# One maximum instruction per chunk, a PSUM ring of two two-bank units and scores in five pieces, in a Perceiver block on eight cores

## The chip, the cores and the metric

One Trainium2 chip, eight NeuronCores. Every core runs the same program on two of the 16 batch elements and nothing passes between cores. The time is the device time of the slowest core, in microseconds (us); a profile is one execution, read on its slowest core.

## The reference, cut to what matters

```
x   : (16, 64, 128)    queries, 64 tokens for each batch element
ctx : (16, 1601, 128)  keys and values
x1 = x + Wo . softmax(q k^T / sqrt(8)) v       16 heads of width 8, q = LN(x) Wq, k = ctx Wk, v = ctx Wv
y1 = u + mamba2(LN(x1))                        a scan over 64 tokens, conv of 4 taps, 4 heads of 64
x3 = y1 + x1 + mlp(LN(y1))                     512 hidden
out = x3 + mixture of 8 experts (342 hidden) on LN(x3), the top 2 by distance
```

All of it is float32. The attention is exact enough for float32 because each key row is held as three bfloat16 terms (high, high, low) against query terms (high, low, high). The change touches the attention and what is loaded for it; the Mamba, MLP and expert stages keep their code.

## The kernel before, in words

On a core there are two batch elements (b) and four groups (g) of four heads, so SLOTS = 8 slots, s = 4b + g. A group is two pairs p of two heads; pair p of the key stack lies in partitions 64p and on, and the two heads of a pair share the 128 query columns (2 heads x 64 tokens).

Per slot:
- **Maxima**, units ("m", s, u): TensorE multiplies the query stack of one pair by a chunk of 401 keys (L530) into a one-bank unit of a ring of NRING = 3 PSUM banks, and VectorE reduces it to a maximum per query row (L1022). Four chunks by two pairs make 8 units a slot. After the last, L1027 makes the row maximum and it is split into two bfloat16 rows of shiftT (by VectorE at L961 and L963 for slots 0 and 1, by GpSimd at L415 and L418 for the others).
- **Turn**, ("t", s, 0): two matmuls (L536, L538) lay the shifted query stack as q_sc, which ScalarE copies (L831).
- **Scores**, ("S", s, r): keys in rows, queries in columns, 13 tiles of 128 keys in four rounds of 4, 4, 4 and 1 tiles, both pairs of a round into two banks; two such pairs of banks alternate (banks 3 to 6). ScalarE takes the exponential of a round in one instruction of 1024 columns (L842).
- **Sums**, ("P", s, r): probs times values, float32, four column groups of 32 (L626), into bank 7. After the last round ScalarE copies it to osum (L857).

The order of every engine's work is one list, `script()`, which each engine walks in the same order: TensorE issues everything in it, ScalarE and VectorE what they read. So a wait of TensorE holds all that stands behind it in the list. LEAD = 5 says how many units of maxima stand ahead of the slot whose scores are computed.

Ahead of the slots stands the preparation: ctx of batch 0 arrives in four chunks; for slot 0 a special key stack is made by the matmuls "g" (L578, weights wk0 already replicated), k_low on ScalarE (L800) and L953 on VectorE. The keys "K" (L589) of all groups are made once for each b, go to k_hi and k_full on ScalarE (L811), k_lo on GpSimd (L404), and from there by six transfers (L342, function `stack`) into k_stack, in which slots 1 to 7 find their rows. The values "v" (L488 to L490) are three bfloat16 matmuls a tile, with ctx_hi and ctx_lo made by ScalarE and GpSimd (L395, L431, L437). All transfers are issued by SyncE, in order.

At the end the units f, i, e and h divide the sums by the denominators, w multiplies by Wo, and L1046 adds x: x1, which starts the next stage. GpSimd between its shift steps splits the experts' weights into two bfloat16 parts (L423, L426, eight times) and makes the conv weights (L443).

The names and lines of the steps below:

```
            sp.dma_start(k_stack[at:at + PAIR, b, :, :], kind[half:half + 64, :])       # L342, 16 rows
            pe.wait_ge(s_stack[b], N_STACK)                     # before ("m", s, u), s > 0
            dve.tensor_reduce(half_max[:, a % 2, p, c:c + 1], o[:, 0:CH], AX.X, ALU.max)  # L1022
```

## Time and profile before

| what | value |
|---|---|
| median of 3 runs | 143.3 us (142.92 to 144.09) |
| profiled execution, span of its slowest core (core 1) | 132.1 us |
| spans of the eight cores | 127.1 to 132.1 us |
| TensorE busy | 114.7 us (87%) |
| VectorE busy | 79.8 us (60%) |
| ScalarE busy | 68.1 us (52%) |
| GpSimd busy | 55.7 us (42%) |
| x1 begins (L1046) | 94.27 us after the span's start |

The profiled execution's own device time is not listed beside its span. The span is from the first to the last instruction; a run's time also holds what lies before and after. The median less this span is 11.2 us. A busy TensorE is not TensorE at its peak: a matmul at half the clock is busy twice as long.

### The profile page before, as it was taken

How to read it: one execution, taken by the hardware profiler on the slowest of the kernel's cores; microseconds unless marked ns; L12 is line 12 of the kernel's file. 1: busy time of each engine (PE TensorE's matmuls, PEld its weight loads, DVE VectorE, ACT ScalarE, POOL GpSimd, SP SyncE). 2: the span in 40 equal slices, each digit the busy share in tenths (PEclk: the TensorE clock that was granted, in tenths of full speed). 3: DMA queues.
4: the chain of work that ended last, by engine and by line, in shares of the span. 5: the costliest groups of instructions: out<-in, count | busy, mean ns of one | idle time of the engine just before them, and what ended most of it. 6: DMA issues, size and time to landing. Idle time of an engine off the chain costs nothing.

```text
span 132.1 us, 3511 instructions; the slowest of 8 cores (127.1 to 132.1 us)
## 1 busy us (share of the span) xinstructions
PE 114.7 (87%) x1319; PEld 78.5 (59%) x1319; DVE 79.8 (60%) x195; ACT 68.1 (52%) x136; POOL 55.7 (42%) x73
## 2 busy tenths in 40 slices
PE   6499995485993799999999998999979889899992
PEld 4254354332242464576766565776869678699992
DVE  6214889913469776544869997085443441598782
ACT  3036993613451156366667688393147418276560
POOL 1450289701439109044090955999247450120000
PEclk9999999955559555558999999999999999999999
DMA  4894009999609999845500032121000000000000
GB/s 69 195 290 146 11 0 154 118 130 315 241 0 145 122 139 296 257 155 165 161 36 5 0 111 62 49 71 40 0 5 0 0 0 0 5 2 0 5 2 20
DMA packets 4872, 11.63 MB, mean 88 GB/s; under 512 B 734, under 2 KB 2150, under 8 KB 4742
## 3 DMA queue, kind: packets, MB, share of 16 engines
q1 hardware_dynamic: 4856, 11.41, 37.5%
q8 instruction: 11, 0.18, 0.6%
q14 instruction: 5, 0.04, 0.1%
HBM read 8.78 MB, written 0.07 MB: 67 GB/s over the span
## 4 chain that ended last, share of the span: by engine, by line
PE 68%; DVE 16%; issue 5%; DMA 4%; POOL 2%; ACT 2%; SPq 1%; DVEq 0%; POOLq 0%
PE ps L626 11%; PE ps L530 10%; PE ps L589 8%; PE ps L604 5%; PE ps L765 4%; PE ps L578 4%; DMA ctx_in<-in_ctx 4%; DVE half_max L1022 3%; DVE q_m L1005 3%; DVE shiftT L963 2%; PE ps L751 2%; PE ps L668 2%; PE ps L757 2%; PE ps L752 2%; POOL pow_out L375 2%
## 5 line engine op out<-in xcount | busy, mean ns | idle before, releaser
L1022 DVE TENSOR_REDUCE half_max<-ps 128x1 f32<-128x401 f32 x64 | 34.4, 571 | 18.4 <-PE ps L530 18.2
L842 ACT ACTIVATE probs<-ps 128x1024 f32<-128x1024 f32 (+1 forms) x32 | 26.8, 867 | 11.9 <-PE ps L604 9.1
L530 PE MATMUL ps<-k_stack,q_m 50*128 50x401 bf16 x64 | 22.0, 404 | 2.4 <-issue 2.0
L626 PE MATMUL ps<-probs,values 128*32 128x192 f32 (+2 forms) x448 | 20.9, 304 | 1.7 <-DVE values L307 1.7
L626 PEld LDWEIGHTS ps<-probs,values 128*32 128x32 f32 (+1 forms) x448 | 12.8, 120 | 10.2 <-issue 6.7
L495 PE MATMUL ps<-spin 128*128 128x256 bf16 x103 | 15.3, 298 | 1.2 <-DVE spin L925 1.2
L604 PE MATMUL ps<-q_sc,k_stack 50*128 50x128 bf16 (+1 forms) x208 | 15.1, 241 | 0.4 <-ACT probs L842 0.3
L404 POOL TENSOR_TENSOR k_lo<-k_full,k_hi 128x401 bf16<-128x401 f32 (+1 forms) x8 | 7.6, 946 | 18.4 <-ACT k_full L811 17.2
L530 PEld LDWEIGHTS ps<-k_stack,q_m 50*128 50x128 bf16 x64 | 5.8, 98 | 14.0 <-DVE half_max L1022 5.8
L495 PEld LDWEIGHTS ps<-spin 128*128 128x128 bf16 x103 | 10.8, 108 | 3.6 <-DVE spin L925 1.2
L426 POOL TENSOR_TENSOR w_lo<-wgu,w_hi 128x684 bf16<-128x684 f32 x8 | 11.9, 1493 | 0.6
L604 PEld LDWEIGHTS ps<-q_sc,k_stack 50*128 50x128 bf16 (+1 forms) x208 | 9.9, 104 | 2.2 <-ACT probs L842 0.7
L914 ACT ACTIVATE gate<-ps,bgu 114x128 f32<-114x128 f32 x24 | 8.1, 367 | 5.5 <-PE ps L757 5.5
L423 POOL TENSOR_TENSOR w_hi<-wgu,one 128x684 bf16<-128x684 f32 x8 | 10.6, 1326 | 0.0
L415 POOL TENSOR_SCALAR shiftT<-row_max 128x2 bf16<-128x2 f32 x6 | 1.4, 225 | 21.7 <-DVE row_max L1027 21.7
L589 PE MATMUL ps<-ctx_in,wkv 128*128 128x401 f32 (+1 forms) x16 | 10.4, 751 | 0.0
L1163 DVE SCALAR_TENSOR_TENSOR hid_e<-ps,bgu,gate 114x128 f32<-114x128 f32 x24 | 8.1, 348 | 1.7 <-ACT gate L914 1.5
L375 POOL TENSOR_TENSOR pow_out<-pow_in,exponents 128x1 f32<-128x1 f32 x6 | 3.3, 554 | 12.5 <-DVE pow_in L941 12.5
L811 ACT ACTIVATE k_hi<-ps,early 128x401 bf16<-128x401 f32 (+1 forms) x8 | 4.8, 598 | 7.0 <-PE ps L589 3.8
L751 PE MATMUL ps<-t_hi,w_hi 128*114 128x128 bf16 x48 | 8.1, 222 | 0.2 <-ACT t_hi L907 0.2
L752 PE MATMUL ps<-t_hi,w_lo 128*114 128x128 bf16 x48 | 7.9, 219 | 0.0
L578 PE MATMUL ps<-ctx_in,early 128*128 128x401 f32 (+1 forms) x8 | 5.4, 827 | 1.9 <-DMA ctx_in<-in_ctx 1.9
(204 smaller groups left out, 210.6 us busy)
## 6 DMA issues: line engine op xcount, KB each, us to landing
wgu<-in_wgu SPq DMA_DIRECT2D x8, 342.0 KB, 8.4
k_stack<-k_hi SPq DMA_DIRECT2D x8, 200.1 KB, 5.9
w<-in_w SPq DMA_DIRECT2D x1, 1368.0 KB
ctx_in<-in_ctx SPq DMA_DIRECT2D x1, 800.5 KB, 7.7
k_stack<-k_lo SPq DMA_DIRECT2D x4, 200.1 KB, 8.9
k_full<-in_cw SPq DMA_DIRECT2D x1, 768.0 KB, 10.0
ctx_in<-in_ctx SPq DMA_DIRECT2D x3, 200.5 KB, 5.8
mid<-in_mid SPq DMA_DIRECT2D x1, 392.0 KB, 10.2
```

What stands on the lines that cost most here:

```text
L423: pool.tensor_tensor(w_hi[:, e], wgu[:, e % NSTAGE], one[:].unsqueeze(2).to_broadcast([P, 2, HE]), ALU.mult).then_inc(s_wsp, 1)
L426: pool.tensor_tensor(w_lo[:, e], wgu[:, e % NSTAGE], w_hi[:, e], ALU.subtract).then_inc(s_wsp, 1)
L495: pe.matmul(bank[:, 0:256], spin[:, 0:P], spin[:], start=True, stop=True)
L530: last = pe.matmul(o[:, 0:CH], q_m[rows_, b, g].rearrange("p r q -> p (r q)"), keys_stack(a)[rows_, chunk(c)], start=True, stop=True)
L578: pe.matmul(ps[:, SCORE_BANK + c, 0:ks.stop - ks.start], wk0, ctx_in[:, 0, ks], start=True, stop=True).then_inc(s_gfirst, 1)
L589: pe.matmul(ps[:, SCORE_BANK + c, 0:ks.stop - ks.start], wkv[:, 0, :], ctx_in[:, b, ks], start=True, stop=True).then_inc(s_keys, 1)
L604: last = pe.matmul(ps[0:keys_of(k), SCORE_BANK + 2 * (n % 2) + p, P * (k % 4):P * (k % 4) + P], keys_stack(s)[rows_, k * P:k * P + keys_of ...
L626: last = pe.matmul(ps[32 * group:32 * group + 32, SUMS_BANK, cols], values[0:m, b, k, VW * g + at:VW * g + at + 32], probs[0:m, n % NPROB, ...
L751: pe.matmul(outs[i], his[i], t_hi[:], start=(i == 0), stop=False, skip_group_check=True)
L752: pe.matmul(outs[i], los[i], t_hi[:], start=False, stop=False, skip_group_check=True)
L842: nc.scalar.activation(probs[0:m, n % NPROB, 0:k, :].rearrange("p k (h c) -> p h k c", h=2), ps[0:m, bank:bank + 2, 0:P * k].rearrange("p ...
L1022: dve.tensor_reduce(half_max[:, a % 2, p, c:c + 1], o[:, 0:CH], AX.X, ALU.max).then_inc(s_by_dve, 1)
```

## The change

- The ring is two units of two banks. A maximum unit ("m", s, c) is both pairs of a chunk, one bank each, and one VectorE instruction reduces both. So 4 units a slot. LEAD is 3.
- Every pair uses 64 rows of k_stack: term t of each of the 16 head rows lies at row 4i + t (TERMS = 4), the fourth row holds ones for the shift. k_stack is filled with ones by a memset of VectorE (the part of slot 0) and two of GpSimd, and the terms are laid over them by transfers that write 32 rows, every fourth.
- Slot 0 reads k_stack like the others. Its rows come by two times three transfers (`first_stack`), one for each half of the keys; slots 1 to 3 by three transfers each (`group_stack`), with the two halves of batch 1's ctx issued between them; batch 1 by three (`batch_stack`). The special stack of slot 0 (g, L578, L800, L953) is gone.
- k_lo is made by VectorE out of PSUM; k_full, ctx_hi, ctx_lo and all splits of the values are gone. The values are single float32 matmuls, ScalarE lays them.
- Scores have five parts a slot, X0, Y0, X1, X2, Y1. X parts take two banks (4, 5) and Y parts one (6). The turn uses bank 6 too, outside the ring. probs holds a whole slot, one buffer.
- Sums: 17 columns of values for one pair and tile, four of them at partitions 64p + 32(k % 2), 128 columns of probs each. osum has 128 columns instead of 256, and the end is one kind of unit, f, with one reciprocal and one product, and one float32 matmul by Wo.
- x, early and wq are issued by ScalarE's queue; all shifts are GpSimd's, and split_expert moves one place ahead.

```
+PARTS = (((0, 0), (1, 0)), ((0, 1),), ((0, 2), (1, 1)), ((0, 3), (1, 3)), ((1, 2),))
+X0, Y0, X1, X2, Y1 = range(len(PARTS))
+LAST_PART = (X0, X1, Y1, X2)
+ORDER = (0, 1, 3, 2)
+    order = [("D", 12, 0), ("K", 0, 0), ("x", 0, 0), ("K", 0, 1), ("q", 0, 0), ("K", 0, 2), ("K", 0, 3), ("q", 0, 1)]
+    order += [("v", 0, 0), ("D", 4, 0)] + m(1) + [("v", 0, 1)]
+    order += m(3) + m(2) + [("D", 4, 0), ("t", 0, 0)] + m(LEAD - 2) + [("S", 0, X0)]
+    extra = {0: [("K", 1, 0), ("K", 1, 1)], 1: [("v", 1, 0), ("v", 1, 1)], 6: [("f", 0, 0)], 7: [None, None, None, ("f", 1, 0)]}
+    for s in range(SLOTS):
         more = [[what] if what else [] for what in extra.get(s, [])] + 4 * [[]]
+        order += [("S", s, Y0)] + more[0] + m(1) + ([("P", s - 1, 2)] if s else [])
+        order += [("S", s, X1)] + more[1] + m(1) + [("P", s, 0)]
+        order += ([("t", s + 1, 0)] if s + 1 < SLOTS else []) + [("S", s, X2)] + more[2] + m(1)
+        order += [("P", s, 1), ("S", s, Y1)] + ([("S", s + 1, X0)] if s + 1 < SLOTS else [])
+        order += [("P", s, 3)] + m(1) + more[3]
+    order += [("P", SLOTS - 1, 2), ("f", 1, 1), ("D", 3, 0), ("w", 0, 0)]
...
+            first_stack(0)
+            first_stack(1)
+            group_stack(1)
+            load_ctx(P + LK, P + LK + 2 * CH, s_ctx1[0])
+            group_stack(2)
+            load_ctx(P + LK + 2 * CH, P + 2 * LK, s_ctx1[1])
+            group_stack(3)
             for e in range(NSTAGE):
                 load_expert(e)
...
+                    sp.dma_start(k_stack[term:P:TERMS, 0, 0, ks], kind[0:P:G, ks])     # first_stack
+                    sp.dma_start(k_stack[term:P:TERMS, 0, g, :], kind[g:P:G, :])       # group_stack
+                    sp.dma_start(k_stack[term:P:TERMS, 1, :, :], kind[:, :])           # batch_stack
...
+                    for p in range(2):                                                 # ("m", a, i)
+                        rows_ = slice(64 * p, 64 * p + 64)
+                        last = pe.matmul(both[:, p, 0:CH], q_m[rows_, b, g].rearrange("p r q -> p (r q)"),
+                                         keys_stack(a)[rows_, chunk(i)], start=True, stop=True)
...
+            def scores(s, u):
+                if u == X0:
+                    pe.wait_ge(s_turned, s + 1)
+                    if s:
+                        pe.wait_ge(s_exp, parts_done(s - 1, X2))
+                elif u == Y0 and s:
+                    pe.wait_ge(s_exp, parts_done(s - 1, Y1))
+                elif u == X1:
+                    pe.wait_ge(s_exp, parts_done(s, X0))
+                elif u == X2:
+                    pe.wait_ge(s_exp, parts_done(s, X1))
+                elif u == Y1:
+                    pe.wait_ge(s_exp, parts_done(s, Y0))
+                    pe.wait_ge(s_turned, min(s + 2, SLOTS))
...
+                        last = pe.matmul(ps[at:at + VW, SUMS_BANK, 0:P], values[0:m, b, k, first:first + VW],
+                                         half_probs(p, r)[0:m, P * c:P * c + P], start=(k < 2), ...)
...
+            def later_keys(o, h):                                                      # ScalarE, K of batch 1
+                for g in range(1, G):
+                    act.wait_ge(s_stack[g], 48)
+                for half in range(2):
+                    act.wait_ge(s_first[half], 48)
...
-                    dve.tensor_reduce(half_max[:, a % 2, p, c:c + 1], o[:, 0:CH], AX.X, ALU.max)
+                    dve.tensor_reduce(half_max[:, a % 2, i, :], both[:, :, 0:CH], AX.X, ALU.max)
```

## Rows read from the trace of the kernel before

**Rows 1.** Page and cores: spans, and granted clock of each core
```profile
core 1: 132.1 us, clock 0.884
core 4: 127.1 us, clock 0.933
```

**Rows 2.** TensorE in time, core 1: start, us, line, operation, [idle before]
```profile
21.26 0.22 PE L536 MATMUL ps<-q_m,ident_bf 128*128 128x128 bf16 x1 [1.42 <-DVE shiftT L963]
...
31.34 0.95 PE L530 MATMUL ps<-k_stack,q_m 50*128 50x401 bf16 x3 [2.04 <-issue]
...
43.61 0.26 PE L536 MATMUL ps<-q_m,ident_bf 128*128 128x128 bf16 x1 [2.77 <-DVE shiftT L963]
...
51.31 0.29 PE L536 MATMUL ps<-q_m,ident_bf 128*128 128x128 bf16 x1
...
73.13 0.22 PE L536 MATMUL ps<-q_m,ident_bf 128*128 128x128 bf16 x1 [0.17 <-POOL shiftT L418]
...
77.83 0.22 PE L536 MATMUL ps<-q_m,ident_bf 128*128 128x128 bf16 x1
```

**Rows 3.** Windows, core 1: stretch, length, busy, PEclk, DMA share, GB/s
```profile
23.00:24.00 1.00, 0.88 (x19) 0.60 (x17) 1.00 (x2) 1.00 (x2) 1.00 (x1) 1.00 1.01 122
...
31.00:32.00 1.00, 0.66 (x3) 0.30 (x3) 0.13 (x1) 0.67 (x2) 0.00 (x0) 0.50 1.03 400
...
29.00:40.00 11.00, 8.96 (x37) 3.22 (x37) 5.02 (x10) 4.32 (x8) 3.51 (x4) 0.50 0.57 177
...
43.00:60.00 17.00, 16.14 (x171) 9.81 (x172) 10.41 (x23) 7.94 (x13) 5.76 (x9) 0.51 0.86 191
```

**Rows 4.** SyncE's queue and the waits of it: issues of the stack
```profile
18.66 2.61 SPq L342 DMA_DIRECT2D k_stack<-k_hi  x4
...
x<-in_x SPq DMA_DIRECT2D x1, 64.0 KB, 1.8
```

**Rows 5.** VectorE in time, core 1: query terms, maxima, x1
```profile
10.84 0.42 DVE L1010 TENSOR_SCALAR q_m<-q_terms,early 128x128 bf16<-128x128 bf16 x2
...
21.92 3.92 DVE L1005 TENSOR_SCALAR q_m<-q_terms,early 128x384 bf16<-128x384 bf16 x2
...
77.00 2.12 DVE L1022 TENSOR_REDUCE half_max<-ps 128x1 f32<-128x401 f32 x4
...
81.62 0.16 DVE L1027 TENSOR_REDUCE row_max<-half_max 128x2 f32<-128x8 f32 x1
...
94.27 0.29 DVE L1046 TENSOR_TENSOR x<-ps,xres 128x128 f32<-128x128 f32 x1 [1.31 <-PE ps L571]
```

**Rows 6.** GpSimd in time, core 1: beside the long L1005, and a shift
```profile
22.86 2.87 POOL L431 TENSOR_TENSOR ctx_hi<-ctx_in,one 128x1601 bf16<-128x1601 f32 x1
...
82.18 0.20 POOL L418 TENSOR_TENSOR shiftT<-row_max,shiftT 128x2 bf16<-128x2 f32 x1
```

**Rows 7.** TensorE in time at full clock, core 1: one pair of units, keys, scores, sums, Wo
```profile
14.44 0.34 PE L530 MATMUL ps<-k_stack,q_m 50*128 50x401 bf16 x2
14.71 0.94 PE L589 MATMUL ps<-ctx_in,wkv 128*128 128x401 f32 x2
...
22.33 0.40 PE L604 MATMUL ps<-q_sc,k_stack 50*128 50x128 bf16 x8
...
73.75 0.64 PE L626 MATMUL ps<-probs,values 128*32 128x192 f32 x16
...
93.11 1.13 PE L571 MATMUL ps<-mid,o_n 128*128 128x128 f32 x8
```

**Rows 8.** ScalarE in time, core 1: three exponentials, a short one, turn, sums
```profile
22.45 2.85 ACT L842 ACTIVATE probs<-ps 128x1024 f32<-128x1024 f32 x3 [0.61 <-PE ps L604]
...
52.00 0.38 ACT L842 ACTIVATE probs<-ps 65x256 f32<-65x256 f32 x1
...
80.77 0.37 ACT L857 COPY osum<-ps 128x256 f32<-128x256 f32 x1
...
83.06 0.27 ACT L831 CAST q_sc<-ps 128x128 bf16<-128x128 f32 x1
```

More of the change, by code:

```diff
@@ L66, in script @@
 def script():
-    units = [("m", s, u) for s in range(SLOTS) for u in range(2 * NCH)]
+    units = [("m", s, c) for s in range(SLOTS) for c in range(NCH)]
     taken = [0]
@@ L378, in times_one, with ones_stack @@
                 return one[:].to_broadcast(shape)
+            def ones_stack(b, first):
+                half = G * LK // 2
+                pool.memset(k_words[:, half * b + first:half * b + half], ones_word).then_inc(s_ones, 1)
             pool.wait_ge(s_pconst, 4)
+            ones_stack(0, (LK + 1) // 2)
             power(1, slice(0, 1))
@@ new lines, in fill @@
+                    for what_ in range(2):
+                        for g in groups:
+                            rows_ = slice(32 * g, 32 * g + 32)
+                            for r in range(2):
+                                last = pe.matmul(o[rows_, LQ * what_:LQ * what_ + LQ], sel[:, what_, r, :],
+                                                 osum[:, a, g, LQ * r:LQ * r + LQ], start=(not what_ and not r),
+                                                 stop=True, skip_group_check=True)
@@ L592, in scores @@
[L592 to L604 removed]
+                for before in range(c + 1):
+                    pe.wait_ge(s_ctx0[before], 16)
@@ L814, in read @@
             def read(what):
                 kind, a, i = what
-                if kind != "q" and not by_act(what):
+                if kind not in "qK" and not by_act(what):
                     return
-                o = filled(act, what)
+                both = filled(act, what)
+                o = both[:, 0, :]
+                if kind == "K":
+                    later_keys(both, i)
                 if kind == "x":
@@ L1249, in lay_out @@
     vecs = np.concatenate([
[L1250 to L1251 removed]
+        cols(bk), cols(low), pair, bq, bq_low,
         cols(g["attn_ln1_w"]), cols(g["attn_ln1_b"]), cols(g["attn_ln2_w"]), cols(g["attn_ln2_b"]),
```

635 lines of the change are left out of this document (258 added, 377 removed).

## Prediction

> **What bounds the kernel now.** The cores come first: all slowest-core readings below are core 1's, the best core is 5.0 us shorter [rows 1]. Then TensorE's line in time, by its turns (L536), one for each slot. At full clock two turns are 4.70 us apart (73.13 to 77.83); at 1.2 GHz 7.70 (43.61 to 51.31). But from the first turn, 21.26, to the second, 43.61, 22.35 us pass [rows 2]. That is where the time lies: the keys' stack is issued from 18.66 [rows 4], and the maxima of slot 1 start at 31.34 [rows 2], when it has landed. While it moves the queue carries 122 GB/s; the plain loads behind it 400 [rows 3]. In the same stretch VectorE makes q_m in 3.92 us beside a GpSimd instruction of 2.87 [rows 5, 6], and after TensorE's idling the granted clock is 0.50 for 11 us and again for 17 [rows 3]. x1 starts at 94.27 [rows 5]; the 37.8 us behind it keep their code.
>
> In a full-clock slot VectorE has eight maxima, 2.12 us for four, and one of 0.16 [rows 5]: 4.4 of the 4.70 us. TensorE has hardly a gap either. So the slots have two bounds near each other, the start has a third of its own.
>
> **Preparation, to the first turn.** Gone: the special stack of slot 0, three value splits, k_full. New: slot 0's keys take the way through transfers. On core 1's times I place the keys of the four chunks at 7.1, 9.0, 11.1 and 12.0 us (end of each matmul pair, bounded by the loads landing at 6.4 us and later and 0.94 us a pair [rows 7]), k_hi at 0.6 after each and k_lo another 0.6. An issue costs SyncE 0.65 us (2.61 for four), a small transfer lands 1.8 us after its issue begins [rows 4]: the first half of slot 0's stack stands at about 13, the second at 16. VectorE comes to the maxima later than that, at 15.5: behind k_lo of chunk 3 (13.4) come three query terms (0.9) and q_m. Bounds for q_m: 3.92 us as now, or 3 x 0.42 = 1.3 from the smaller shape, three times as wide [rows 5]; I take 1.3, since GpSimd's large instructions beside it are gone: its memset of 3202 words, from about 6.5, takes at most twice the 2.87 us of 1601 columns [rows 6] and ends by 12.3. TensorE puts 13 value matmuls in between, 0.27 us each (1.13 for four of this shape in two records each [rows 7]), and the ring has only two units, so the four maxima spread to 20.8. Two GpSimd shift steps from 81.62+0.16 (end of the row maximum) to the end of L418 at 82.38, 0.6 us [rows 5, 6], replace VectorE's 1.65. First turn **22.0** (now 21.26), its scores at 22.6. GpSimd's first memset, 2401 words, at most 4.3 us by the same rate, stands ahead of the power of the first layer norm; the stack's way hides it, and without that cover it would cost up to 2 us.
>
> From 21.92 to 25.84 VectorE's q_m ends within 0.11 us of the GpSimd instruction's end at 25.73 [rows 5, 6]. The Trainium skill, SBUF — State Buffer, section on the two separate sides, says that the two engines share one port pair which one instruction holds whole. By that rule the memset of GpSimd could hold it too, if it came late.
>
> **Slot by slot.** A unit of both pairs costs TensorE 0.27 us (14.44 to 14.71), where one pair alone costs as much; a block of 8 scores 0.33; 4 tiles of sums 0.57, with the same 256 columns and four column groups after [rows 7]. ScalarE: 0.95 us an X part (2.85 for three); 0.38 for 256 columns, so 0.57 for 512; turn 0.27, osum 0.28 [rows 8]. VectorE: a double maximum is bounded by 1.06 (two of now) and 0.91 (slope between 8 and 401 columns, (0.53 - 0.16) / 393 us, times 802, plus its constant [rows 5]). I take 0.95: 4 x 0.95 + 0.16 = 3.96 a slot, 0.4 less. ScalarE: 2 x 0.95 + 2 x 0.57 + 0.38 + 0.27 + 0.28 = 3.97. TensorE: 1.1 units, 1.9 sums, 1.2 scores, 0.15 turn: 4.35.
>
> They wait for each other, as X parts have one buffer. From TensorE's start on X0: Y1's exponential ends at 0.75, X0's at 1.70, Y0's at 2.27; the last sums end 2.05, osum 2.55, X1's exponential 3.50; only then X2's scores, a unit, sums of round 1 (3.93 to 4.50), Y1's scores and X0 at **4.74**. VectorE keeps up (units at 0.53, 1.03, 2.21, 3.65). So the saved maxima are given back by this wait on ScalarE and the slot stays at 4.7.
>
> Slot 0 holds the keys of batch 1: two units, each 2 x 0.94 on TensorE, then 1.2 of k_hi on ScalarE and 0.6 of k_lo behind; the second needs the first's banks. +4.0: 22.6 + 8.7 = 31.3. ScalarE waits there for all stacks of batch 0: at the loads' rate group 3 lands at 22.3, ScalarE asks at 24.3. Queued behind that wait are X1's exponential, the turn, and so TensorE. Slot 1 holds 13 value matmuls, 3.4: 39.4. Six slots of 4.74: 67.8. The end: last exponential, sums, osum, f, reciprocal of 64 columns, product, two matmuls by Wo: 3.8, x1 at **71.6**, all at full clock.
>
> The batch 1 stack is issued from 29.6, lands at 35 at 400 GB/s and at 44 at 122; the first unit that needs it stands at 40.1. The new transfers write 32 rows spread over all partitions, the old 16 neighbouring ones, the loads all 128; I hold the loads' rate nearer, and allow 1.0 us for what is lost: 72.6. The experts' splits and shifts on GpSimd, 2.9 us in each slot of 4.7, stay hidden, as do the later weight loads, which follow them.
>
> **Clock.** Core 1 lost most of 28 us to 1.2 GHz, core 4 is 5.0 us shorter with a mean grant of 0.933 [rows 1, 3]. Both falls followed idle TensorE around stack transfers. The new start has waits too (16 to 22). I take 15 us at the lower level, between none and 28: 15 x (1 - 4.70/7.70) = 5.9. x1 at 78.5, 15.8 earlier.
>
> **Sum.** 94.27 - 78.5 = 15.8; span 116.3. Its surroundings taken as 11.2 us, by which the profiled execution stands at the median, 143.3 - 15.8 = **127.5 us**.
>
> **Rivals.**
> 1. No low clock, ScalarE-bound slots of 4.2 us: x1 at 69, time 118 to 122. For it: no idle of TensorE over 2 us remains on paper. Chance 0.2.
> 2. The stacks keep 122 GB/s [rows 3]: group 3 lands at 26.8 instead of 24.3 asked, batch 1 at 44. 2.5 + 1.5 - 1.0 allowed = 3 later: 130.5. For it: a copy inside SBUF may be what is slow. Chance 0.12. The Trainium skill, SBUF — State Buffer, section "Door 1: The DMA port swizzle", ties the rate to the ports that the partitions reach, 104 GB/s measured for partitions 0..15; it agrees with 122 and gives the new rows all ports. The same page of the Trainium skill has about 2 us fixed for every transfer, which speaks against slot 0's new way.
> 3. The slots grow: exponentials and turn share bank 6 and X parts have one buffer; if the waits add 1 us a slot, 133.5. Chance 0.14.
> 4. Slower: the turn, X1 and X2 waits break TensorE's work in each slot, and the clock stays at 1.2 GHz through all of the attention. 49 us behind 22.6 become 49 x 7.70/4.70 = 80: x1 at 103, time 152. It decides from (94.3 - 72.6) / 0.39 = 56 us at the low level on. Against: core 1 rose to full at 60 with no more work on TensorE than before it. Chance 0.05.
> 5. The gap only moves: ScalarE's wait for the stacks holds slot 0 as long as the old one held slot 1, 142 to 144. Against: the stack is asked in portions and issued 4 us earlier. Chance 0.04.
> 6. The double maximum costs 1.14 us, two old ones: 4.7 a slot again, hidden in the loop; no change to the sum.
>
> Forecast 0.45 (124 to 130). Range 119.5 to 136.5: forecast, rivals 2 and 3, and most of 1. About 1% is what can be told from no change: faster 0.91, within 1% 0.04, slower 0.05.
>
> **What would show it.** Turns at 22, 29.5, 38 and then every 4.7 at full clock; the double maximum near 0.95; the stack transfers above 200 GB/s; L1005's counterpart under 1.5 us; x1 near 78. Wrong if the first turn is past 26, if ScalarE's k_hi of batch 1 waits over 3 us for transfers, or if slots at full clock take over 5.5 us.

## The result, and the profile after

| | before | after |
|---|---|---|
| median, us | 143.1 (142.6 to 146.3, six runs) | 119.85 (117.5 to 124.7, six runs) |
| ratio of after to before | | 0.825 (0.814 to 0.836) |
| profiled execution: span of the slowest core | 132.1 | 115.7 |
| its own time | not listed | 117.5 |

The ratio puts the kernel after at 0.825 x 143.1 = 118.1 us. The forecast was 127.5 and its range ended at 119.5, so the time fell below it. The span was forecast at 116.3 us and x1 at 78.5; they came at 115.7 and 77.94. The ratio leaves out executions in which one group of four cores ran slower than the other, at a lower clock, so it does not equal the quotient of the two medians. Below, each experiment is told by its median and the spans of its cores.

The cores of the kernel after (first to last instruction, mean granted clock), to be set against [rows 1]:

```profile
core 1: 113.1 us, clock 0.970
...
core 6: 115.7 us, clock 0.956
```

All eight lie within 2.6 us. TensorE's turns (L550 in this kernel) on core 6, the slowest, answer to [rows 2]:

```profile
20.48 0.31 PE L550 MATMUL ps<-q_m,ident_bf 128*128 128x128 bf16 x1
31.07 0.29 PE L550 MATMUL ps<-q_m,ident_bf 128*128 128x128 bf16 x1
39.65 0.23 PE L550 MATMUL ps<-q_m,ident_bf 128*128 128x128 bf16 x1
45.43 0.22 PE L550 MATMUL ps<-q_m,ident_bf 128*128 128x128 bf16 x1 [0.72 <-issue]
50.59 0.22 PE L550 MATMUL ps<-q_m,ident_bf 128*128 128x128 bf16 x1 [0.68 <-issue]
57.35 0.22 PE L550 MATMUL ps<-q_m,ident_bf 128*128 128x128 bf16 x1 [0.83 <-issue]
62.51 0.22 PE L550 MATMUL ps<-q_m,ident_bf 128*128 128x128 bf16 x1 [0.69 <-issue]
```

From first to second turn there are 10.6 us on this core and 8.5 to 9.1 on the other seven, where there were 22.35 on cores 1 and 7 of the kernel before and 18.3 to 18.8 on its other six. From the third turn on the slots take 5.78, 5.16, 6.76, 5.16 and 5.90 us (the eighth turn is at 68.41), not 4.74. The later turns have a gap of about 0.7 us ahead of them. The windows of the same core (stretch, length, busy of PE, PEld, DVE, ACT, POOL, granted clock, DMA share, GB/s) answer to [rows 3]:

```profile
20.00:25.00 5.00, 5.00 (x24) 2.50 (x21) 1.49 (x2) 1.78 (x3) 0.00 (x0) 0.50 0.63 206
29.00:32.00 3.00, 3.00 (x26) 0.96 (x24) 1.56 (x3) 1.58 (x4) 2.82 (x4) 0.53 0.01 3
32.00:34.00 2.00, 2.00 (x37) 1.17 (x36) 1.41 (x2) 0.81 (x3) 0.36 (x1) 0.85 0.96 384
45.00:51.00 6.00, 4.87 (x94) 2.81 (x94) 4.60 (x6) 3.84 (x8) 3.94 (x9) 1.00 0.54 179
```

The stack of the second batch moves at 384 GB/s, against 122 before. On this core the clock is low from 18.9 to 25.8 and from 29.2 to 32.6 us, 10 us together, and full to the end of the attention from there. The other seven are low once between 18 and 26 us, for 3 to 7 us, and core 7 again from 55.2 to 62.0. The line of VectorE and GpSimd to one turn, same core:

```profile
59.72 1.89 DVE L985 TENSOR_REDUCE half_max<-ps 128x2 f32<-128x802 f32 x2 [0.72 <-PE ps L514]
61.65 0.16 DVE L990 TENSOR_REDUCE row_max<-half_max 128x2 f32<-128x8 f32 x1
...
61.90 0.22 POOL L406 TENSOR_SCALAR shiftT<-row_max 128x2 bf16<-128x2 f32 x1 [1.81 <-DVE row_max L990]
62.20 0.20 POOL L408 TENSOR_TENSOR shiftT<-row_max,shiftT 128x2 bf16<-128x2 f32 x1
...
77.94 0.29 DVE L997 TENSOR_TENSOR x<-ps,xres 128x128 f32<-128x128 f32 x1 [0.58 <-PE ps L532]
```

The row maximum starts at 61.65 and the turn that needs it at 62.51: 0.86 us of row maximum and two shift steps, of which TensorE's earlier work covers 0.17; for the other 0.69 it stands.

### The profile page after: what moved, and what is told of

Its sections match the earlier page's. It is cut to its first block, busy times and chain, and to the rows that moved or that the text cites. A ratio compares the mean times of both kernels' runs of the same rounds, so it can differ in the third digit from the quotient of the medians.

```text
span 115.7 us, 3201 instructions; the slowest of 8 cores (113.1 to 115.7 us)
## 1 busy us (share of the span) xinstructions
PE 97.2 (84%) x1245; PEld 67.8 (59%) x1245; DVE 65.1 (56%) x161; ACT 59.2 (51%) x128; POOL 43.3 (37%) x63
## 4 chain that ended last, share of the span: by engine, by line
PE 57%; DMA 10%; DVE 10%; SPq 7%; issue 7%; ACT 4%; POOL 2%; ACTq 0%; DVEq 0%
PE ps L591 13%; PE ps L575 6%; DMA k_words<-k_lo 6%; PE ps L514 5%; PE ps L730 5%; DMA early<-in_early 5%; SPq L333 4%; PE ps L499 3%; PE ps L716 3%; DVE half_max L985 3%; PE ps L633 2%; PE ps L722 2%; PE ps L717 2%; SPq L327 2%; ACT probs L821 2%
## 5 line engine op out<-in xcount | busy, mean ns | idle before, releaser
L985 DVE TENSOR_REDUCE half_max<-ps 128x2 f32<-128x802 f32 x32 | 31.0, 988 | 9.6 <-PE ps L514 9.4
L821 ACT ACTIVATE probs<-ps 128x1024 f32<-128x1024 f32 (+2 forms) x40 | 27.4, 726 | 7.5 <-PE ps L575 7.4
L591 PE MATMUL ps<-probs,values 128*17 128x128 f32 (+1 forms) x416 | 19.5, 283 | 1.0 <-issue 0.4
L514 PE MATMUL ps<-k_words,q_m 64*128 64x401 bf16 x64 | 12.0, 360 | 3.0 <-DVE half_max L985 2.5
L575 PE MATMUL ps<-q_sc,k_words 64*128 64x128 bf16 (+1 forms) x208 | 13.8, 228 | 0.3 <-ACT probs L821 0.2
L591 PEld LDWEIGHTS ps<-probs,values 128*17 128x17 f32 (+1 forms) x416 | 10.0, 99 | 6.9 <-issue 5.6
L575 PEld LDWEIGHTS ps<-q_sc,k_words 64*128 64x128 bf16 (+1 forms) x208 | 8.6, 99 | 6.0 <-ACT probs L821 3.2
L412 POOL TENSOR_TENSOR w_hi<-wgu,one 128x684 bf16<-128x684 f32 x8 | 10.6, 1327 | 0.0
L925 DVE SCALAR_TENSOR_TENSOR k_lo<-ps,early,k_hi 128x401 bf16<-128x401 f32 (+1 forms) x8 | 4.8, 633 | 8.0 <-ACT k_hi L776 5.8
L804 ACT CAST q_sc<-ps 128x128 bf16<-128x128 f32 x8 | 2.1, 265 | 10.6 <-PE ps L552 10.6
L730 PE MATMUL ps<-w,hid_e 114*128 114x128 f32 x48 | 6.9, 283 | 0.0
L499 PE MATMUL ps<-wq,front 128*128 128x128 f32 (+1 forms) x52 | 6.8, 281 | 0.0
```

The lines of the kernel that those rows point to most:

```text
L412: pool.tensor_tensor(w_hi[:, e], wgu[:, e % NSTAGE], one[:].unsqueeze(2).to_broadcast([P, 2, HE]), ALU.mult).then_inc(s_wsp, 1)
L499: last = pe.matmul(both[0:n, k // 4 % 2, at:at + P], ctx_in[:, a, ks], wv, start=True, stop=True)
L514: last = pe.matmul(both[:, p, 0:CH], q_m[rows_, b, g].rearrange("p r q -> p (r q)"), keys_stack(a)[rows_, chunk(i)], start=True, stop=True)
L575: last = pe.matmul(ps[0:keys_of(k), first + j, P * i:P * i + P], keys_stack(s)[rows_, k * P:k * P + keys_of(k)], q_sc[rows_, s % 2, :], st ...
L591: last = pe.matmul(ps[at:at + VW, SUMS_BANK, 0:P], values[0:m, b, k, first:first + VW], half_probs(p, r)[0:m, P * c:P * c + P], start=(k < 2),
L730: last = pe.matmul(ps[:, e % 2, 0:P], hid_e[:, (NH * e + n) % (2 * NH), :], w2[:, e, n, :], start=(n == 0), stop=(n == NH - 1))
```

## The experiments

### The kernel before once more

No edit. 

> The kernel before, unchanged. It settles what lies between a run's time and the span of its slowest core: the first profile of it has a span of 132.1 us against a median of 143.1, 11 us apart, while the changed kernel's fastest run is 117.47 us with a slowest span of 115.7, 1.8 us apart. Theory 1 (the profiled execution of before was an unusually short one): the timed runs show slowest spans of 139 to 142 us, about 2 us below their times, from longer stretches at the lower clock. Theory 2 (something outside the span takes 11 us in this kernel and 2 in the other): the spans are near 132 and the times near 143.

Measured: 142.8 us (140.5 to 144.1). With these, 32 executions of the kernel before were timed with the spans of their cores, beside one experiment or another: 4 took 132.7 to 135.0 us, 28 took 140.5 to 146.5. In every one the time less the span of the slowest core is 1.7 to 1.8 us, and so it is in the kernel after (117.5 less 115.7). Theory 1 holds. In the 28 at least one core has a mean clock of 0.75 to 0.83. Cores 5 and 0 of the profiled execution, their spans first, then TensorE on core 5 (start, us, [idle before]) and windows of that core:

```profile
core 0: 128.9 us, clock 0.934
...
core 5: 138.8 us, clock 0.828
```
```profile
44.67 0.64 PE L626 MATMUL ps<-probs,values 128*32 128x192 f32 x14
49.80 0.42 PE L626 MATMUL ps<-probs,values 128*32 128x64 f32 x2 [4.49 <-issue]
```
```profile
42.00:46.00 4.00, 3.18 (x62) 1.96 (x62) 3.68 (x8) 3.02 (x5) 3.21 (x4) 1.00 1.02 125
...
50.00:86.00 36.00, 36.00 (x397) 20.95 (x399) 18.65 (x40) 17.10 (x28) 12.80 (x19) 0.50 0.25 84
```

TensorE stands 4.5 us in the middle of one group of sums, whose other 14 matmuls had run, and the profile marks it "issue": the engine waits for nothing that the profile shows. From then on the clock is 0.50 for 36 us while TensorE is busy the whole time; a slot takes 7.7 us. In the execution that the forecast read, core 1 was slow from 43 to 60 [rows 3] and then came back, and no core stayed low: one of the rare short ones.

The same stall stands in that execution too, and there the clock comes back. Its core 4 (TensorE, then windows):

```profile
50.04 0.42 PE L626 MATMUL ps<-probs,values 128*32 128x64 f32 x2 [4.21 <-issue]
```
```profile
46.00:50.00 4.00, 0.00 (x0) 0.00 (x0) 1.66 (x5) 0.31 (x1) 0.19 (x1) 0.84 0.97 238
50.00:54.00 4.00, 3.96 (x40) 2.81 (x40) 1.31 (x3) 1.82 (x3) 1.30 (x3) 0.50 0.87 284
54.00:58.00 4.00, 4.00 (x59) 2.68 (x58) 2.26 (x4) 2.34 (x5) 1.90 (x2) 0.81 0.53 190
```

In the two traces of this kernel nine cores stand 4.2 to 4.5 us inside the sums at 45 to 52 us. Eight of them are at the full clock again after 6.8 us at the low one; core 5 above is the one that stays. What makes the one stay is open.

### Terms in every third row, in the kernel before

```
-TERM_AT = (0, 16, 34)      SHIFT_AT = 32
+TERM_AT = (0, 1, 2)        SHIFT_AT = 48
-   sp.dma_start(k_stack[at:at + PAIR, b, :, :], ...)
+   sp.dma_start(k_stack[at:half + 48:3, b, :, :], ...)
```

> The kernel before with one edit: the three terms of a head row lie in every third row (3i, 3i+1, 3i+2) of the 48 rows, not in three blocks of 16 neighbouring rows; the same number of transfers and bytes, the same result. Theory 1 (the rows that a transfer writes set its rate, so the spread rows of the change brought the stack's speed): the stack moves at over 180 GB/s instead of 122, slot 1's maxima start 3 to 5 us earlier than 31.3 us, the stall at slot 4 shrinks, time 134 to 139 us. Theory 2 (a copy inside SBUF is slow as such and the change won by portions and order): still about 122 GB/s, time within 1% of before.

Measured: 144.9 us (138.6 to 145.7), no gain. Both theories missed: the rate lies between theirs, and the time of theory 1 did not come. But the cores without a long low clock are shorter, and the stack moves faster (spans of two cores; then windows of core 6 and of core 5):

```profile
core 5: 136.8 us, clock 0.813
core 6: 120.2 us, clock 0.957
```
```profile
22.00:26.00 4.00, 2.19 (x39) 1.77 (x40) 3.62 (x3) 1.96 (x4) 2.30 (x1) 1.00 1.02 162
```
```profile
48.00:86.00 38.00, 38.00 (x438) 22.01 (x439) 19.49 (x42) 19.75 (x31) 14.27 (x23) 0.50 0.22 73
```

162 GB/s against 122, spans of 120 to 123 us in five cores against 127 to 129, and three cores that stay at 0.50 for 34 to 41 us and set the time. A faster stack alone is worth 6 us on a core and nothing on the chip.

### The kernel before without the second stack

```
-            stack(1)
+            sp.wait_ge(s_khi, 2 * NCH)
+            sp.wait_ge(s_klo, 2 * NCH)
-                        pe.wait_ge(s_stack[b], N_STACK)
+                        pe.wait_ge(s_stack[0], N_STACK)
```

> The kernel before without the twelve transfers of the second batch's stack; slots 4 to 7 read the first batch's stack in its place, so the output for the second batch is not the reference's. Theory 1 (code loading): in every core of the kernel before that reaches 45 us at full clock, TensorE stands for 4.2 to 4.5 us with 'issue' as the reason in the middle of a group of L626, while the ring carries 115 to 140 GB/s of stack and one packet of the instruction queue; after that stall the granted clock is 0.50 for up to 36 us. Without those transfers the stall is under 1 us in all eight cores, no core is at the low clock for more than 8 us after 45 us, all spans are between 117 and 131 us, and the time is 119 to 132 us (before: 141 to 144). Rival A (the old loop can't leave the low clock by itself): some core still shows 0.50 from about 45 to 85 us, and the time stays above 138 us. Rival B (the stall is a wait for data of the second stack or of other loads): the stall goes too, but so it would for Theory 1; told apart by the place: theory 1 wants the stall inside a group of sums that reads nothing of the stack.

Measured: 144.0 us (137.0 to 145.4). Theory 1 missed its number: the stall was not tied to the stack. Five cores still stood 1.2 to 3.1 us and two more 0.9, now beside the weight loads that had moved up. Core 4 with the stall (TensorE, then windows), core 0 without a long one (window):

```profile
49.12 0.42 PE L627 MATMUL ps<-probs,values 128*32 128x64 f32 x2 [3.12 <-issue]
```
```profile
46.00:50.00 4.00, 0.88 (x7) 0.37 (x11) 1.83 (x5) 0.48 (x1) 0.36 (x1) 0.85 0.76 227
50.00:90.00 40.00, 40.00 (x456) 23.60 (x460) 20.48 (x43) 20.49 (x33) 14.41 (x23) 0.50 0.17 57
```
```profile
50.00:90.00 40.00, 37.77 (x644) 27.09 (x642) 25.50 (x63) 25.36 (x49) 25.07 (x32) 1.00 0.18 54
```

456 matmuls in 40 us against 644: span 140.6 against 120.6 us for the same program. Rival A holds for this run: four cores (1, 2, 4 and 5) are low from 48 to 50 us on for 41 to 44 us. It is no rule of the loop: core 7, low from 43.8, came back at 60.9.

### And with nothing queued at the stall's place

```
-            for e in range(NSTAGE):
+            for e in range(2):
...
+            sp.wait_ge(s_exp, 4 * ROUNDS + 1)
             sp.dma_start(wout[:], A["wout"]).then_inc(s_wout, 16)
```

> The kernel before without the second batch's stack, as in the earlier run without it (slots 4 to 7 read the first batch's stack; the output is not the reference's), and now also with the loads of wout, wfc, wproj, bgu, b2, w2 and six of the eight experts issued only when slot 4's first exponentials are done, so that little is in the queue between 42 and 50 us. In the earlier run five of eight cores stood 1.2 to 3.1 us at 46 to 50 us inside a group of sums (marked issue) while 200 to 280 GB/s of weight loads ran, and the ones with 1.5 us and more were at 0.50 from there to 90 us. Theory 1 (TensorE's instructions are loaded through the same queues and come late when these are full; the fall of the clock follows the stall): no stall over 0.7 us there, no core at 0.50 after 50 us, all spans 117 to 124 us before what the late experts cost (they are needed by GpSimd one a slot and can add up to 5 us): 119 to 129 us. Rival A (the stall has another cause, such as code itself): stalls of 2 to 3 us stay at 46 to 50 us and spans of 137 us and more with them. Rival B (no stall, but the clock falls all the same): spans over 137 us with no idle stretch over 0.7 us.

Measured: 155.7 us (155.2 to 158.2), as TensorE waits 3 to 4 us for VectorE at 60 to 65 us and 6 to 8 us for GpSimd's shift at 75 to 82 in most cores: the late loads cost far more than the 5 us allowed. What was asked is answered between 42 and 50 us. Core 7 and core 3:

```profile
42.00:50.00 8.00, 6.95 (x128) 4.70 (x122) 6.99 (x15) 5.94 (x10) 4.22 (x7) 1.00 0.05 19
```
```profile
42.00:50.00 8.00, 7.49 (x80) 4.30 (x81) 5.40 (x12) 3.86 (x6) 1.73 (x4) 0.50 0.04 15
50.00:74.00 24.00, 24.00 (x259) 14.28 (x262) 11.05 (x23) 10.70 (x18) 8.00 (x13) 0.50 0.01 2
```

With 19 GB/s on the queues no core stalls inside the sums. The packets of the trace say what the stall is. A DMA queue of its own carries packets of 16 KB for TensorE's instructions; in core 5 of the kernel before one begins at 46.74 us and has landed at 48.48, and TensorE goes on at 49.80. In nine traces of this study TensorE has 51 gaps of 0.35 us and more, marked issue, inside its sums, and in every one it goes on 1.3 to 1.6 us after such a packet has landed. So the code comes late beside full queues. The Trainium skill, Runtime: NRT & Kernel Launch, section Instruction fetch mechanics, has each engine's sequencer fetch its code in blocks of 16 KiB over a DMA queue of its own, at a cost mostly hidden; the packets agree, and the cost was 0.4 to 4.5 us in these gaps.

Three cores (3, 5 and 6) were low from 26 to 27 us on, at about the time at which a wait of 3.1 to 3.3 us began; 3 and 5 stayed low to 105 us, 6 to 63, without a code stall. The other five had the same wait and were back by 37 us. So the code stall is one occasion of a long low stretch, not the only one, and a wait does not settle whether it becomes long.

### The two row halves together, in the kernel before

```
-        order += [("S", s, 0)] + m(1) + [("P", s - 1, 2)] + m(1)
-        order += [("P", s - 1, 3)] + m(1) + [("S", s, 1)] + more[0] + m(1)
+        order += [("S", s, 0)] + m(2) + [("P", s - 1, 2), ("P", s - 1, 3)] + m(2)
+        order += [("S", s, 1)] + more[0] + [("S", s, 2)] + more[1] + m(2) + [("P", s, 0)]
...
```

> The kernel before with the maxima units of the two row halves of a chunk next to each other in slots 1 to 7 instead of one at a time; everything else, the stack transfers and the three-bank ring too, as it was. The question is why the loop of the kernel before stays at 0.50 for up to 40 us after a stall, when the loop of after comes back in 4 to 6 us. Theory 1 (both row halves at work at once is what the new loop has and the old one hasn't): cores that stall 4 us at 50 us are back at 1.00 within 15 us, and the time falls to 128 to 134 us. Rival A (it is the sums' 17 columns and 128 rows, or the 64 rows of the scores): the low clock lasts as long as before, 141 to 145 us. Rival B (the three banks are too few for pairs, and the loop gets slower by itself): undisturbed cores, 127 to 129 us before, go over 131 us.

The edit also puts two parts of the sums side by side, and two parts of the scores. Measured: 131.2 us (130.6 to 131.7) beside 143.05. Four cores still stall 3.8 to 4.1 us, with slow transfers as before. One of them is core 5, its span and windows:

```profile
core 5: 126.1 us, clock 0.932
```
```profile
46.00:50.00 4.00, 0.36 (x12) 0.15 (x4) 2.22 (x5) 0.69 (x1) 0.60 (x1) 0.83 0.98 225
50.00:54.00 4.00, 3.54 (x44) 2.71 (x45) 1.23 (x3) 1.98 (x4) 1.48 (x3) 0.50 0.85 295
54.00:58.00 4.00, 3.99 (x62) 2.60 (x60) 2.12 (x4) 2.14 (x5) 1.71 (x2) 0.82 0.57 199
```

The same stall, and the clock is back after 6.8 us. Taken alone this core shows nothing new: eight of nine stalled cores in the unchanged loop came back as fast (core 4 above). What the run shows is that no core stayed low in any of its four executions (all mean clocks 0.88 or more), where 28 of 32 executions of the kernel before have a core at 0.83 or less. Of the 12 us, about 9 are that missing core; against the short executions of the kernel before, near 133.8 us, the order is worth 2 to 3 us by its slots (5.64 and 4.93 us for 6.03 and 5.26). No engine has less to do; only the order of the list is changed.

Theory 1's number came, its reason is not shown. The edit groups sums and scores too, and the row halves hardly overlap: of eight pairs between 57.9 and 67 us in core 5 three take 0.33 to 0.39 us, as one alone does, the others 0.62 to 0.78. Which of the three groupings ends the long low clock was not told apart.

### The halves apart, in the kernel after

```
+                    half(0)
+                    if after in "SP":
+                        return lambda: half(1).then_inc(s_filled, 1)
```

> The kernel after with the second row half's maxima matmul of each unit in the loop issued behind the next group of scores or sums instead of right behind the first half's; same matmuls, same double maximum, same units. Theory 1 (the two row halves working side by side bring the clock back): cores that fall to 0.50 at 20 to 33 us stay there for over 20 us, some to the end of the attention, at slots of 7 to 8 us, and the time is 124 to 138 us. Rival A (the sums of 17 columns, the five pieces or something else brings it back): 1.00 from 35 us on as in the kernel after, the maxima come 0.3 to 0.6 us later in each slot, 118 to 123 us. A slot of 5.2 at full clock that grows by 0.6 or less says the delay itself is not the price.

Measured: 122.8 us (121.6 to 123.8), 3 to 5 us slower than the kernel after, but Rival A's number. No core stays low. Five cores fall in the loop for 3.4 to 6.8 us and come back, core 5 twice, behind gaps of 0.5 to 0.7 us:

```profile
core 5: 121.0 us, clock 0.915
```
```profile
46.00:50.00 4.00, 4.00 (x46) 2.29 (x46) 1.99 (x2) 2.30 (x4) 0.96 (x1) 0.50 0.59 181
```

The slots grow by 0.3 to 1.1 us (5.69 for 5.16), about 2.5 us in sum, which is most of the loss. So the halves together are not needed in the new loop. Which of its other parts (64 rows instead of 50, sums of 17 columns at four places, scores of both pairs in a part) keeps it from a long low clock was not told apart.

### Neighbouring rows, in the kernel after

```
-  k_stack[term:P:TERMS, 1, :, :]
+  k_stack[32 * term:32 * term + 32, 1, :, :]        (and the same for slots 0 to 3)
```

> The kernel after with every stack transfer writing 32 neighbouring rows (32 times the term) instead of every fourth row; same sizes, same issues; the terms then lie in wrong rows and the output is not the reference's. Theory 1: the transfers fall from about 384 GB/s to 100 to 190 GB/s, the second batch's stack (1.2 MB) takes 7 to 12 us instead of 3.7, the second turn comes 2 to 5 us later, and a stall of TensorE marked issue of over 1.5 us appears in some cores at 40 to 50 us as in the kernel before, with a stretch at 0.50 behind it: 123 to 132 us. Rival: the rate is set by the transfer's size and not by its rows: 117 to 120 us as the kernel after.

Measured: 121.6 us (121.1 to 122.6). Two issues of the second batch's stack (KB each, us from issue to landing), a window of core 0, and its stall:

```profile
k_words<-k_hi SPq DMA_DIRECT2D x2, 400.2 KB, 7.1
```
```profile
36.00:40.00 4.00, 4.00 (x61) 2.77 (x59) 1.59 (x3) 2.92 (x6) 1.62 (x3) 1.00 1.03 116
```
```profile
46.98 0.94 PE L591 MATMUL ps<-probs,values 128*17 128x128 f32 x11 [2.20 <-issue]
```

116 GB/s instead of 384, and all eight cores now stall 1.9 to 2.2 us inside their sums at 44 to 47 us. The second turns hardly move (the transfers of 100 KB land in 3.7 instead of 3.1 us), and the time lies below the 123 expected at the least. The price of the rows is 1.8 us between the medians, 3.5 against 118.1; it stands in the slot that holds the stall (7.5 to 7.9 us for 5.8), so it is the late code and no wait for the rows themselves. The Trainium skill, SBUF — State Buffer, section "Door 1: The DMA port swizzle", ties the rate to the ports that the partitions reach; the trace agrees in the direction. Its 189 GB/s for partitions 0..31 is more than the 116 measured here, and the measurement decides.

### One unit more ahead

```
-  m(LEAD - 2) + [("S", 0, X0)]
+  m(LEAD - 2) + [("S", 0, X0)] + m(1)
```

> The changed kernel with one more unit of maxima ahead (a unit behind the first scores of slot 0, so eight before the slots instead of seven). Theory 1 (at full clock each slot waits for its own row maximum, then GpSimd's two shift steps, then the turn: 5.16 us a slot where 4.74 were forecast): turns at full clock 4.6 to 4.8 us apart, no wait of 0.7 us before them, time 2 to 4 us under the changed kernel's fast runs (118 us). Theory 2 (the slot is bound by the one buffer of the X parts and the exponentials anyway): 5.1 to 5.2 a slot, time within 1 us of the changed kernel.

Measured: 115.5 us (115.0 to 116.3). Theory 1 holds. Slots at full clock are now 4.4 to 4.9 us, with no gap ahead of the turn, but one takes 9.4 in core 2 and 6.0 to 8.0 in the others (turns, a window, core 2):

```profile
43.74 0.23 PE L550 MATMUL ps<-q_m,ident_bf 128*128 128x128 bf16 x1
48.24 0.23 PE L550 MATMUL ps<-q_m,ident_bf 128*128 128x128 bf16 x1
57.65 0.29 PE L550 MATMUL ps<-q_m,ident_bf 128*128 128x128 bf16 x1
```
```profile
52.00:58.00 6.00, 6.00 (x72) 3.13 (x72) 3.24 (x5) 3.40 (x5) 2.41 (x4) 0.52 0.25 99
```

Five cores have a stall of 1.1 to 2.0 us, marked issue, inside the sums at 49 to 52 us. Behind it three of them (0, 2 and 6) are at the low clock for 3.4 to 6.8 us.

### The largest load last, and the scalings on ScalarE

```
-            sp.dma_start(w2[:], A["w2"]).then_inc(s_w2, 16)
             for e in range(NSTAGE, E):
                 load_expert(e)
+            sp.dma_start(w2[:], A["w2"]).then_inc(s_w2, 16)
```

> The kernel after with one unit more ahead (115.5 us in an earlier run) and the 1368 KB load of w2 issued behind the last expert's load instead of ahead of the third. In that earlier run six of eight cores showed a TensorE stall marked issue of 1.1 to 2.0 us at about 50 us inside L591, with 0.52 granted for some 6 us behind it, and a slot of 9.4 us between slots of 4.5. Theory 1 (the code load waits behind queued loads): with less queued at 46 to 52 us the stall is under 0.7 us, no low clock there, and the time 111 to 114 us. Rival A (the stall does not come from the queued loads): 115 to 116 us. Rival B: w2 lands too late for its reader and the time grows to over 116.5.

Measured: 113.8 us (113.6 to 115.0). The stall marked issue is gone in all cores; a wait of 1.24 us for VectorE stands in its place, and one slot still takes 6.0 to 7.3 us. VectorE's four scalings stand ahead of that wait. They go to ScalarE behind the attention:

```
-                    if (a, i) == (5, 2):
-                        scaled_by_channel()
+                nc.scalar.mul(skip[:, c, :], ident, vec(V_D + c)).then_inc(s_scaled, 1)
+                nc.scalar.mul(wout_n[:, c, :], wout[:, c, :], vec(V_NW + c)).then_inc(s_scaled, 1)
```

> As the run before it, and the four scalings of skip and wout_n leave VectorE's line in slot 5 (0.82, 1.03, 0.28, 0.28 us there, the first two beside a GpSimd instruction) for ScalarE behind the attention. Theory 1: VectorE bounds the slots when one more unit is ahead, so 1 to 2.2 us go: 110 to 113 us. Rival A: the slot is bound by TensorE in that place and nothing goes: as the run before it within 0.5 us. Rival B: ScalarE's four instructions, about 0.3 us each, are late for the state-space part and the time grows by 1 us.

Measured: 112.0 us (111.8 to 112.2), spans 107.4 to 110.2, the fastest kernel of the study: 6 us under the kernel after. The slots of its core 6 from the third turn on are 4.43, 4.67, 4.60, 4.60 and 5.13 us.

### Own buffers, and the key groups apart

Batch 1's keys in buffers k_hi1 and k_lo1, first in the kernel after and then on the fastest; and the second key and value groups two places later in their slot:

```
-    extra = {0: [("K", 1, 0), ("K", 1, 1)], 1: [("v", 1, 0), ("v", 1, 1)],
+    extra = {0: [("K", 1, 0), None, ("K", 1, 1)], 1: [("v", 1, 0), None, ("v", 1, 1)],
```

> The changed kernel with own k_hi and k_lo buffers for batch 1, so that ScalarE does not wait for batch 0's stacks before it writes batch 1's keys. Theory 1 (that wait, 2.5 us in slot 0 at 23.4 to 25.9 us, holds the second turn): the second turn 2 to 3 us earlier than 31.07, time 2 to 3 us less than the changed kernel. Theory 2 (TensorE at the lower clock and the ring hold slot 0 as long): second turn within 1 us of now, time the same.

> The fastest so far (one more unit ahead, w2 last, scalings on ScalarE: 112.0 us) with the second batch's keys in buffers of their own, so that ScalarE's keys need not wait for the first batch's stacks. In the kernel after that buffer alone changed nothing (119.3 us), though its second turn came 1.4 us earlier. Theory 1: now no later slack eats the gain; the waits before k_lo (1.47 and 0.74 us at 26 to 31 us) shorten, 0.5 to 1.5 us go: 110.5 to 111.5 us. Rival: slots 1 and 2 are bound by TensorE's own work there (two key groups of 1.7 to 2.5 us, value groups of 3.4 us) and nothing goes: 112.0 us within 0.4.

> The fastest so far (112.0 us) with the second batch's second group of keys, and its second group of values, two places later in their slot, so that the ring's other unit serves maxima between them. There slots 1 and 2 take 8.8 us each, in it TensorE waits 1.47 and 0.74 us for k_lo and works 4.1 us at the keys and 3.4 at the values. Theory 1 (the ring of two is held by the two key groups, each for matmul, k_hi and k_lo, about 3 us): 1 to 2 us go, 110 to 111 us. Rival: the maxima only wait in another place and the turn comes as late, 112 us within 0.4, or the second batch's stack is asked 2 us later and slot 4 waits for it, 113 to 114.

> As the run before it, and with the second batch's keys in buffers of their own (that alone on the fastest gave 113.8 us median, 112.7 to 113.5 in its undisturbed runs, spans of 107 to 112 us). Theory 1: with the key groups apart ScalarE's wait for the stacks is what is left, and own buffers take 0.5 to 1 us more: 109.5 to 110.5 us. Rival: equal to the run before it within 0.5 us.

Measured: 119.3 (117.9 to 119.7), 113.8 (112.7 to 121.6), 112.9 (112.5 to 122.3) and 112.4 us (112.0 to 113.6). None beats 112.0. With own buffers the slowest core's second turn comes at 29.62 instead of 31.07, but these are different cores (3 and 6): over all cores first to second turn takes 8.2 to 9.1 us where the kernel after has 8.5 to 9.1 and once 10.6. The wait of 2.54 us was only in small part one for the stacks: in core 6 of the kernel after the last of them lands at 25.7, and the keys' matmuls at 1.2 GHz end at 25.3. With own buffers 0.9 to 1.9 us of the wait are left. A slot of 7.0 us, with 0.56 granted from 58 to 64 us, stands later in core 3. With the groups apart first to second turn takes 6.8 to 7.9 us, where the fastest kernel has 8.3 to 9.5; the next slot takes 8.9 us in six cores and 10.2 to 10.3 in two, for 8.8, and the one behind it 5.9 for 4.4. The maxima wait in another place, as the rival said.

### Two maxima for each unit

```
-  dve.tensor_reduce(half_max[:, a % 2, i, :], both[:, :, 0:CH], AX.X, ALU.max)
+  dve.tensor_reduce(half_max[:, a % 2, i, 0:1], both[:, 0, 0:CH], AX.X, ALU.max)
+  dve.tensor_reduce(half_max[:, a % 2, i, 1:2], both[:, 1, 0:CH], AX.X, ALU.max)
```

> The kernel after with two maxima of 128 x 401 for each unit instead of one of 128 x 802. Measured so far: 0.99 us for the double one, 0.94 when two follow each other, and 0.42 us as a mean for the single one in the kernel before. Theory 1: the double instruction is worth little by itself, a single one costs 0.5 us and the pair 0.95 to 1.05, so 0 to +1.5 us: 117.5 to 121 us. Rival A (two single ones cost 0.84): the row maximum closes 0.15 us earlier in each slot, 1 us faster. Rival B (VectorE's fixed cost a instruction shows): the pair costs 1.2, eight slots by 0.8, 6 us slower.

Measured: 118.45 us (118.2 to 120.0), as the kernel after. Two of the instructions in time:

```profile
43.58 0.56 DVE L986 TENSOR_REDUCE half_max<-ps 128x1 f32<-128x401 f32 x1
44.06 0.56 DVE L985 TENSOR_REDUCE half_max<-ps 128x1 f32<-128x401 f32 x1
```

A single maximum follows the last in 0.48 us, so two cost 0.96, and the double one 0.94 when two follow each other. A slot at full clock takes 5.29 us instead of 5.16; the times do not show it. The instruction that gives the change its name is worth at most that by itself.

### The memset beside the query terms

```
+            pool.wait_ge(s_qlow, G)
             ones_stack(1, 0)
```

> The kernel after with GpSimd's memset of the second batch's ones (2.8 us) held until the query terms are asked for, so that it runs beside VectorE's two q_m instructions (0.55 us together in the kernel after). Theory 1 (VectorE's instruction that has both sides in SBUF waits for GpSimd's to end): the q_m instructions take up to 2.8 us instead of 0.55, and the first turn comes 1 to 2.5 us later; the time by 0 to 2 us more, 118 to 120.5. Rival A (the shape was the price in the kernel before): q_m stays at 0.55 us and the time at 117.5 to 118.5.

Measured: 119.4 us (118.5 to 120.4). VectorE and GpSimd of this kernel, then VectorE of the kernel after:

```profile
14.28 2.15 DVE L967 TENSOR_SCALAR q_m<-q_terms,early 128x384 bf16<-128x384 bf16 x2
...
13.33 2.77 POOL L389 MEMSET k_words<- 128x3202 f32 x1 [5.22 <-ACT q_low L792]
```
```profile
13.17 0.55 DVE L966 TENSOR_SCALAR q_m<-q_terms,early 128x384 bf16<-128x384 bf16 x2
```

The two instructions take 2.15 us beside the memset and end 0.33 us behind it, and 0.55 us alone; the first turn comes about 1 us later. [rows 5, 6] had shown the same with 3.92 us. The Trainium skill, SBUF — State Buffer, section on the two separate sides, has one instruction of the two engines hold the shared port pair whole, and these times agree.

The kernel before pays for this a second time. VectorE's second shift step beside GpSimd's split of the values, core 1:

```profile
40.34 3.13 DVE L963 TENSOR_TENSOR shiftT<-row_max,shiftT 128x2 bf16<-128x2 f32 x1
...
40.23 3.22 POOL L437 TENSOR_TENSOR ctx_lo<-ctx_in,ctx_hi 128x1601 bf16<-128x1601 f32 x1
```

On cores 1 and 7 GpSimd starts 0.1 us ahead, and VectorE's two columns take 3.1 us and end with it; on the other six VectorE starts first and takes 0.88. The second turn stands behind it, 2.77 us in [rows 2] where those six wait 0.46, and the low clock from 43 to 60 us begins there. In the kernel after the shift steps are GpSimd's and take 0.20 to 0.23 us. This is read from the trace; no run isolates its price.

## Why the prediction was wrong, step by step

- **What surrounds the span, 11.2 us: the step that failed.** It was the median less the span of another, rarer execution. Time less span is 1.8 us in each of the 32 executions of the kernel before, and after. The profiled span of 132.1 belongs to an execution of about 133.9 us; the median's executions have a core of 141 us. With 1.8 the forecast span of 116.3 gives 118.1 us, which is where the ratio puts the kernel after. The remaining 9.4 us were no surroundings but a gain that the forecast did not see: a core that stays at the low clock. 28 of the 32 executions of the kernel before have one with a mean clock of 0.75 to 0.83; in the one of them that was profiled it stays at 1.2 GHz for 37.5 us. In the profiled execution of the kernel after the lowest mean is 0.941.
- **Clock.** Forecast 15 us at the low level, 5.9 us lost; measured about 10, in two stretches, so some 4 us lost at the same price. The forecast took it as a matter of waits. What matters as much is whether a core comes back from it: in four kernels with the old loop some cores stayed low for 34 us and more, while others came back within 7 behind the same stall. Rival 4, the new loop at 1.2 GHz throughout, did not come; it was the old loop that came near it.
- **First turn** 22.0: measured 20.48. q_m was put at 1.3 us and cost 0.55. Second and third turn 29.5 and 38: measured 31.07 and 39.65, so 10.59 and 8.58 us where 7.5 and 8.5 were forecast. The low clock of this core and ScalarE's wait of 2.54 us, forecast at nothing, lie in the first; some 0.7 us of that wait are the stacks.
- **A slot at full clock, 4.74: mis-sized, 5.16.** The forecast's ledger of a slot has X1's exponential as the last wait, ending 3.50 us after X0's start (measured 3.43), and no row maximum and shift ahead of the turn. These came later: the turn stands at 3.88, 0.45 us behind the exponential, and 5.16 less 0.45 is 4.7. One unit more ahead took it back: slots of 4.4 to 4.9 us, 2.6 us in all (118.1 to 115.5). The slot of 6.76 held VectorE's scalings, 1.05 us, which the ledger left out, and a gap of 0.42 marked issue.
- **Double maximum** 0.95: measured 0.94 to 0.99. The single one was overpriced: 0.48, not 0.53, so the saving of 0.4 us a slot never was.
- **Stack at the loads' rate**: 384 GB/s. Right, and rival 2 was wrong by its rate for the new rows; its price of 3 us was near (1.8 to 3.5 measured with neighbouring rows), but by another mechanism: not a wait for the rows, but a code stall of 2 us beside the slow transfers.
- x1 at 78.5 and the 37.8 us behind it: measured 77.94 and 37.8. That x1 matched is luck. At full clock with the 1.0 allowed it was forecast at 72.6. The third turn came 1.65 us late, with some 4 us of low clock in it, and from there to x1 it took 38.3 us at full clock where 34.6 were forecast. So the 5.9 set aside for the clock paid mostly for slots that were too short on paper.
- One row is from another core than its caption says: the eight scores in 0.40 us at 22.33 [rows 7] are core 4's. Core 1 has 0.40 us for eight too, at 23.53, so the 0.33 of the forecast keeps its ground.

Where the 25 us come from, as far as it can be told: 9.2 are the core that stayed low (143.1 less 133.9), and which part of the change ends that is open. The other 15.8 lie between the two profiled executions. Core 1 before and core 6 after, in us: start to first turn 21.26 and 20.48, first to second 22.35 and 10.59, second to third 7.70 and 8.58, third to fourth 10.53 and 5.78, fourth to seventh 15.99 and 17.08, seventh turn to x1 16.44 and 15.43. So nearly all of it is gained ahead of the fourth turn, which before stood here:

```profile
61.84 0.23 PE L536 MATMUL ps<-q_m,ident_bf 128*128 128x128 bf16 x1
```

The loop at full clock gained nothing. Of the gain ahead of the fourth turn runs isolate one part, the spread rows of the stack, 1.8 to 3.5 us; what the rest owes to the stack asked in portions, to the shifts on GpSimd and to the values without splits is open.

## What to carry to other kernels

Read the spans and clocks of all cores in several executions before taking a profile as the median's: time less the slowest span is nearly constant, so a gap of 11 us says that another execution was profiled. For an "issue" gap in the middle of a group of equal matmuls look at the instruction packets: here each such gap ended 1.3 to 1.6 us after one had landed beside full queues. Where the code is needed send little else; moving the load of 1368 KB behind the others was worth 1.7 us (115.5 to 113.8). Add to a slot's ledger what must happen between the last maximum and the turn, not only the engines' sums. And when a new order of the list ends a long low clock, change one grouping at a time: the 12 us of this study's reordering can't be put down to one of three.

## What was not expected of the hardware

- A TensorE that was busy in all of 36 us (397 matmuls) stayed at a granted clock of 0.50. The same stall of 4.2 to 4.5 us in the same loop was followed by 6.8 us at 0.50 in eight cores and by 37.5 in one. Mostly the clock fell behind idling of 1 to 5 us, in the kernel with the halves apart behind gaps of 0.5 to 0.7.
- TensorE stood up to 4.5 us for code beside 125 GB/s of slow copies inside SBUF, up to 2.0 in the kernel before with the faster ones, and not at all at 19 GB/s. In all 51 gaps it went on 1.3 to 1.6 us after a packet of 16 KB had landed.
- A copy of 400 KB to 32 neighbouring partitions lands in 7.1 us, to every fourth partition in 2.9; for 50 KB there is no difference (2.0 and 1.9).
- VectorE's shift step of two columns took 0.88 us where it started before GpSimd's instruction of 1601 columns, and 3.13 where it started 0.1 us after it.
